# Edge counts of a graph kernel: window of 32 targets with a joined key, in place of 64 targets against all sources

**Trace summary.** How to read it: one execution, slowest core, us unless ns; L and a number is a source line. 1 busy time by engine, 2 the same in 40 slices (tenths; PEclk the granted TensorE clock), 3 DMA queues, 4 the chain that set the end, 5 groups by cost and what they waited for, 6 DMA issues and landing times.

```text
span 1014.5 us, 15078 instructions
## 1 busy us (share of the span) xinstructions
PE 967.5 (95%) x4904; PEld 472.2 (47%) x4904; DVE 669.1 (66%) x1262; ACT 365.7 (36%) x520; POOL 85.2 (8%) x66
## 2 busy tenths in 40 slices
PE   6899999998999799998999899999999999999997
PEld 2444444444555554444444344444444444445443
DVE  5776767664243767999999999999233334542258
ACT  0224344545587442344313322111632231144342
POOL 1000011111011100210211100000400010010000
PEclk9999999999999899999999999999999999999999
DMA  8634443444211115565553155551001003110014
GB/s 276 231 116 132 131 123 114 145 135 126 95 42 43 52 55 195 163 217 191 169 174 102 64 158 146 175 145 53 1 21 42 1 22 114 63 42 1 1 52 154
DMA packets 59445, 108.59 MB, mean 107 GB/s; under 512 B 6497, under 2 KB 6966, under 8 KB 59386
## 3 DMA queue, kind: packets, MB, share of 16 engines
q1 hardware_dynamic: 38522, 68.45, 22.0%
q10 hardware_dynamic: 20864, 39.33, 11.9%
HBM read 95.24 MB, written 12.52 MB: 106 GB/s over the span
## 4 chain that ended last, share of the span: by engine, by line
PE 78%; DVE 14%; DMA 3%; issue 2%; ACT 2%; POOL 1%; DVEq 0%; ACTq 0%; SPq 0%
PE Dp L610 25%; PE Dp L637 23%; PE T L551 11%; PE Dp L512 10%; PE Dp L662 4%; DVE acc L1128 4%; PE T L584 2%; PE T L535 1%; DVE stt L1219 1%; PE Dp L672 1%; DVE Zraw L1238 1%; DVE w L1256 1%; DMA Zraw<-in_basis 1%; DVE mcol L1082 1%; DVE acc L1283 1%
## 5 line engine op out<-in xcount | busy, mean ns | idle before, releaser
L610 PE MATMUL Dp<-W,hT 128*128 128x512 f16 x1320 | 296.9, 381 | 5.9 <-ACT hT L821 4.6
L610 PEld LDWEIGHTS Dp<-W,hT 128*128 128x128 f16 x1320 | 127.0, 98 | 150.9 <-ACT hT L821 6.6
L637 PE MATMUL Dp<-Zraw,A 128*128 128x512 f16 x800 | 173.3, 379 | 0.0
L1128 DVE SCALAR_TENSOR_TENSOR acc<-stage,att,acc 128x512 f32<-128x512 f32 x232 | 168.1, 792 | 1.4 <-DMA stage<-in_basis 1.4
L637 PE MATMUL Dp<-Zraw,AT 128*128 128x512 f16 x600 | 130.8, 379 | 0.5 <-DVE Zraw L1196 0.5
L551 PE MATMUL T<-Zraw,W 128*128 128x512 f32 x240 | 114.6, 615 | 10.8 <-DVE W L1011 8.5
L637 PEld LDWEIGHTS Dp<-Zraw,A 128*128 128x128 f16 x800 | 78.2, 98 | 93.9
L512 PE MATMUL Dp<-Zraw 128*128 x594 | 111.6, 343 | 3.9 <-issue 3.3
L1056 DVE TENSOR_SCALAR Zraw<-hT,w 128x1280 f16 x198 | 102.7, 561 | 0.0
L821 ACT ACTIVATE hT<-T 128x1024 f16<-128x1024 f32 x70 | 71.5, 1021 | 85.0 <-PE T L584 80.1
L1050 DVE SCALAR_TENSOR_TENSOR Zraw<-w,hT 128x256 f16 x99 | 49.8, 503 | 65.4 <-PE Dp L512 46.6
(11 more groups left out here) (158 smaller groups left out, 772.2 us busy)
## 6 DMA issues: line engine op xcount, KB each, us to landing
Zraw<-in_basis SPq DMA_DIRECT2D x120, 256.0 KB, 3.0
stage<-in_basis SPq DMA_DIRECT2D x120, 256.0 KB, 2.9
xres<-w ACTq DMA_DIRECT2D x30, 256.0 KB, 2.0
xr<-xres ACTq DMA_DIRECT2D x30, 256.0 KB, 2.6
wst<-in_Wn ACTq DMA_DIRECT2D x4, 1024.0 KB, 5.6
wst<-in_Ws ACTq DMA_DIRECT2D x4, 1024.0 KB, 5.5
wst<-mixd ACTq DMA_DIRECT2D x4, 1024.0 KB, 5.4
wst<-in_root ACTq DMA_DIRECT2D x3, 1024.0 KB, 6.1
```

The costliest lines, as they stand in the source:

```text
L610: last = nc.tensor.matmul(Dp[:, j, m, :], hT[:, j, hp, k * P:(k + 1) * P], weights_of(u, m)[:, wp, k, :], start=(n == 0), stop=(n == 3 * K ...
L637: last = nc.tensor.matmul(sum_bank(t), a[:, k, ds(t * P, P)], Z[:, r, h, k, :], start=(n == 0), stop=(n == count - 1))
L1128: last = v.scalar_tensor_tensor(part, stage[:, q, :], a, part, ALU.mult, ALU.add)
```

**Starting point.**

| what | value |
|---|---|
| median of 3 runs (lowest, highest) | 1015.59 us (1014.8, 1017.13) |
| profiled execution, its time / its span | 1016.28 us / 1014.5 us |
| PE busy over the span | 967.5 us (95%) |
| VectorE busy over the span | 669.1 us (66%) |
| ScalarE busy over the span | 365.7 us (36%) |
| chain that ended last, PE / VectorE | 78% / 14% |
| same chain, line 512 (the count products) / line 551 (the mixes) | 10% / 11% |

**Task.**

```python
x, src, dst, edge_type_2 = setup_inputs()           # dst sorted, edge_type_2 in {0, 1}
agg = segment_sum(h[src], dst, num_segments=1250)   # layers 0, 1 and 3 (layer 0 scaled by the degrees)
deg = segment_sum(ones_like(dst), dst, 1250)
w = einsum('rb,bio->rio', att, basis)               # layer 2: 30 bases of 512 x 512, two relations
msg = where(edge_type == 0, gate0 * x_j @ w[0], gate1 * x_j @ w[1])
agg = segment_sum(msg, row, 1250)
```

**Change tried.** A window now covers 32 targets (40 windows). The row that was the source is now 128 wide and holds the source modulo 128; the other is a key of 32 targets x 10 source tiles x 2 relations, 640 wide. A pair is four products of 320 columns. The result lies turned, so ScalarE writes it to a buffer B (two blocks of 128 targets); TensorE turns B into A in five groups of four per block, and VectorE adds the two relations of B into AT and adds the identity on its diagonal. The degrees, an accumulated output of ScalarE before, become ten products per block with a column of ones. Of the three or more pairs of a window the first and the last are written out with fixed slots, and a loop with the data's count takes those between, in two slots of its own. The mixes are spread evenly over the windows. The loads of the mixes keep eight slots, four of them now in `stage`. The square root for the degrees moves behind the first dense tile, and its function's table is asked for ahead of that. VectorE's windows are written out, not looped over.

```diff
-WIN = 64
+WIN = 32
+PER = P // WIN
 NWIN = NP // WIN
-OH = 4
+FIXED = 2
+OH = 2 * FIXED
+MORE = 2
 LN_SCALE = 512.0
-MIX_WIN = 5
+KEYS = WIN * REL * NT
+HALF = KEYS // 2
+COUNT_STEPS = ((0,), (1, 2), (3,), (4,))
 MIX_FIRST = 3
...
-        oh_src = zview(2 * NP * 2 * OH)
-        oh_dst = zview(2 * P * 2 * OH)
-        iota_n = hview(2 * NP)
-        code = hview(2 * P)
-        negw = hview(4 * NWIN).bitcast(f32)
+        oh_key = zview(2 * KEYS * 2 * (OH + MORE))
+        oh_lo = zview(2 * P * 2 * (OH + MORE))
+        iota_n = hview(2 * KEYS)
+        wkey = hview(4 * NWIN).bitcast(f32)
...
+        lo_f = typ_i.bitcast(f32)
...
-        zview(4 * NWIN)
-        mix_in = [zview(4 * D).bitcast(f32) for _ in range(MIX_SLOTS)]
+        zview(2 * (2 * NT * D) - (2 * (KEYS + P) * 2 * (OH + MORE) + 5 * 4 * NWIN))
+        B = zview(2 * 2 * NT * REL * P).rearrange("p (j s r c) -> p j s r c", j=2, s=NT, r=REL)
+        mix_in = [stage[:, q, :] for q in range(KT)] + [zview(4 * D).bitcast(f32) for _ in range(MIX_SLOTS - KT)]
...
+        def count_bank(t, g):
+
+            return (T[:, 0, :], Dp[:, 0, 2, :])[(5 * t + g) % 2]
+
+        LAST_BANKS = [Dp[:, 0, 1, :], Dp[:, 1, 1, :], Dp[:, 0, 2, :]]
+        DG = Dp[:, 1, 2, 0:2 * NT]
+
+        def mix_share(w):
+
+            rest = PAIRS * (GROUPS - 1)
+            return (w + 1) * rest // NWIN - w * rest // NWIN
+
+        def groups_done(w):
+
+            rest = PAIRS * (GROUPS - 1)
+            return 1 + (w + 1) * rest // NWIN // PAIRS
...
             word = eng.value_load(tbl[0:1, ds(w, 1)], min_val=0, max_val=(NWIN * CHUNKS // 2 << 16) - 1)
             why = "packed so, from values clamped there"
             first = nc.s_assert_within(eng.snap(word & 255), 0, CHUNKS - 2 * LEAST, skip_runtime_bounds_check_because=why)
-            pairs = nc.s_assert_within(eng.snap((word >> 8) & 255), LEAST, CHUNKS // 2, skip_runtime_bounds_check_because=why)
-            return first, pairs, eng.snap(word >> 16)
+            more = nc.s_assert_within(eng.snap((word >> 8) & 255), LEAST - FIXED, CHUNKS // 2 - FIXED, skip_runtime_bounds_check_because=why)
+            return first, more, eng.snap(word >> 16)
...
-            def pair_product(ready, slot, j, start, stop):
-
-                pe.wait_ge(s_oh, ready)
+            def pair_product(slot, j, start=False, stop=False):
+
                 for q in range(2):
-                    for c in range(0, NP, D):
-                        w = min(D, NP - c)
-                        last = nc.tensor.matmul(Df[:, j, c:c + w], oh_dst[:, ds(slot * (2 * P) + q * P, P)],
-                                                oh_src[:, ds(slot * (2 * NP) + (q * NP + c), w)],
+                    for b in range(2):
+                        last = nc.tensor.matmul(Dp[:, j, b, 0:HALF], oh_lo[:, ds(slot * (2 * P) + q * P, P)],
+                                                oh_key[:, ds(slot * (2 * KEYS) + (q * KEYS + b * HALF), HALF)],
                                                 start=start and q == 0, stop=stop and q == 1)
-                last.then_inc(s_win if stop else s_ohu, 1)
+                return last
             def window(w, j):
-                _, pairs, base = window_range(pe, w)
-                wait(pe, s_wev, w * 2 - 2)
-                pair_product(base + 1, pe.snap(base & (OH - 1)), j, True, False)
-                with pe.Fori(1, pairs - 1) as i:
-                    pair_product(base + i + 1, pe.snap((base + i) & (OH - 1)), j, False, False)
-                pair_product(base + pairs, pe.snap((base + pairs + (OH - 1)) & (OH - 1)), j, False, True)
-                pe.wait_ge(s_win, w + 1)
-                pe.sem_inc(s_ohu, 1)
-
-            def turn_counts(t, g, bank=T[:, 0, :]):
-
-                pe.wait_ge(s_wev, t * 4 + 4)
-                wait(pe, s_ate, t * 3 + g)
-                for q, m in enumerate(range(4 * g, min(4 * g + 4, NT))):
-                    if m == t:
-                        nc.tensor.matmul(bank[:, q * P:(q + 1) * P], ident[:, :], ident[:, :], start=True, stop=False)
-                    for r in range(REL):
-                        last = nc.tensor.matmul(bank[:, q * P:(q + 1) * P],
-                                                A[:, r, ds(t, 1), m * P:(m + 1) * P].rearrange("p a c -> p (a c)"),
-                                                ident[:, :], start=(r == 0 and m != t), stop=(r == REL - 1))
+                _, more, base = window_range(pe, w)
+                wait(pe, s_wev, w - 1)
+                pe.wait_ge(s_oh, FIXED * w + 1)
+                pair_product(FIXED * (w % 2), j, start=True)
+                with pe.Fori(0, more) as i:
+                    pe.wait_ge(s_more, base + i + 1)
+                    pair_product(pe.snap(((base + i) & (MORE - 1)) + OH), j).then_inc(s_moreu, 1)
+                pe.wait_ge(s_oh, FIXED * (w + 1))
+                pair_product(FIXED * (w % 2) + 1, j, stop=True).then_inc(s_win, 1)
+
+            def turn_counts(t, g, bank):
+
+                pe.wait_ge(s_wev, PER * (t + 1))
+                for r in range(REL):
+                    for i in range(2):
+                        last = nc.tensor.matmul(bank[:, (2 * r + i) * P:(2 * r + i + 1) * P], B[:, t % 2, 2 * g + i, r, :],
+                                                ident[:, :], start=True, stop=True)
                 last.then_inc(s_at, 1)
-            pe.sem_inc(s_ohu, OH)
+            def degrees(t):
+
+                pe.wait_ge(s_sum, 2 * t + 2)
+                for m in range(NT):
+                    last = nc.tensor.matmul(DG[:, 2 * t:2 * t + 2], AT[:, m, t * P:(t + 1) * P], onec[:, :],
+                                            start=(m == 0), stop=(m == NT - 1))
+                last.then_inc(s_deg, 1)
+
+            pe.sem_inc(s_moreu, MORE)
             mixed = [0]
             def mix(count):
...
                 mixed[0] += count
             mix(PAIRS)
-            pe.wait_ge(s_const, 9)
+            pe.wait_ge(s_const, 10)
             pe.wait_ge(s_tbl, 1)
-            for t in range(NT):
-                window(2 * t, 0)
-                if t:
-                    turn_counts(t - 1, 0)
-                mix(MIX_WIN - 2)
-                if t:
-                    turn_counts(t - 1, 1)
-                mix(2)
-                window(2 * t + 1, 1)
-                mix(MIX_WIN - 2)
-                if t:
-                    turn_counts(t - 1, 2)
-                mix(2)
-            mix(PAIRS * GROUPS - mixed[0])
-            pe.wait_ge(s_ate, 3 * (NT - 1))
+            for w in range(NWIN):
+                window(w, w % 2)
+                t = w // PER - 1
+                if t >= 0:
+                    for g in COUNT_STEPS[w % PER]:
+                        wait(pe, s_ate, 5 * t + g - 1)
+                        turn_counts(t, g, count_bank(t, g))
+                    if w % PER == 2:
+                        degrees(t)
+                mix(mix_share(w))
+            assert mixed[0] == PAIRS * GROUPS
+            pe.wait_ge(s_ate, 5 * (NT - 1))
             pe.wait_ge(s_mxe, GROUPS)
...
-                    if u == 0 and t < 3:
-                        turn_counts(NT - 1, t, Dp[:, 1, 2, :])
-                    if u == 0 and t == 3:
+                    if u == 0 and t == 0:
+                        degrees(NT - 1)
+                        for g in range(3):
+                            turn_counts(NT - 1, g, LAST_BANKS[g])
+                    if u == 0 and t == 2:
+                        for g in range(3, 5):
+                            pe.wait_ge(s_ate, 5 * (NT - 1) + g - 2)
+                            turn_counts(NT - 1, g, LAST_BANKS[g - 3])
+                    if u == 0 and t == 5:
+                        pe.wait_ge(s_ate, 5 * NT)
                         spread()
...
-            def window_out(w, j, t):
+            def window_out(w):
+
+                t, a = w // PER, (w % PER) * WIN
                 act.wait_ge(s_win, w + 1)
-                for r in range(REL):
-                    nc.scalar.activation(A[WIN * j:WIN * (j + 1), r, ds(t, 1), :],
-                                         Dp[WIN * r:WIN * (r + 1), j, :, :].rearrange("p j d -> p (j d)")[:, 0:NP],
-                                         ACT.Copy, accum_out=dg[WIN * j:WIN * (j + 1), r, ds(t, 1)]).then_inc(s_wev, 1)
-
-            def turned_out(t, g, bank=T[:, 0, :]):
-                act.wait_ge(s_at, t * 3 + (g + 1))
-                n = min(4, NT - 4 * g)
-                nc.scalar.activation(AT[:, 4 * g:4 * g + n, ds(t * P, P)],
-                                     bank[:, 0:n * P].rearrange("p (m c) -> p m c", m=n), ACT.Copy).then_inc(s_ate, 1)
+                if t > 1 and w % PER == 0:
+                    act.wait_ge(s_ate, 5 * (t - 1))
+                    act.wait_ge(s_sum, 2 * (t - 1))
+                nc.scalar.activation(B[:, t % 2, :, :, a:a + WIN].rearrange("p s r (b d) -> p b (s r) d", b=2),
```

(169 more changed lines are left out.)

**Outcome.** The edit saved 3.7% of the run time.

| what | before | after |
|---|---|---|
| median (lowest, highest) | 1016.36 us (1014.8, 1017.91) | 978.3 us (977.54, 980.0) |
| ratio, 95% interval | | 0.963 (0.9611 to 0.965) |
| span of the profiled execution | 1014.5 us | 975.8 us |
| first dense tile of layer 0 starts | 252.58 us | 214.28 us |
| from there to the end | 761.9 us | 761.5 us |

A forecast was written before the change was run, and what follows sets the result against it. The prediction took TensorE to set the pace in the stage of counts, with VectorE or the hand-over eating a good part of its saving; 1015.6 - 14 (stage) - 4 (its end) gave near 998 us, range 978 to 1022.

The forecast's parts named there:

- 980 us if TensorE stays the limit: Stage of counts: if TensorE rather than VectorE stays the limit, the time is 980 us, not 998; no chance given.
- TensorE is the limit, and its net saving is 36 us: Stage of counts: TensorE sets the pace; products save 44 us, degrees add some 8 us, net -36 us.
- VectorE's rows: 130 us, and 12 us for the sums into AT: VectorE in the stage of counts: new 640-wide and 128-wide rows take 130 us, sums for AT add about 12.
- The start of a window costs VectorE 1.47 us: VectorE's 1.47 us standstill, 40 times not 20, costs up to 29 us more; the stage gains only 10 to 15.
- The end of the stage gains 3 to 4 us: Before the first dense tile: the square root moves off the path, which gains 3 to 4 us.
- The way to the slower side: Window start, loop entry and slower 640-wide comparison make VectorE need 6 us a window: 1030 us; chance of slower 0.24.

**Why the prediction had the direction and the limit right, and half the size.**

The forecast was 998 us (18 us faster); measured were 978.3 us (38 us faster), at the very edge of the range. The main cause of the measured outcome: in the stage of counts TensorE sets the pace, before and after, and the change takes some 100,000 columns from it (253,440 to 153,600). The trace has the products busy for 111.6 us before and 74.2 us after, TensorE is 97% busy in both stretches of windows, and up to the first dense tile it is busy 38.35 us less while its idle time stays at 21.0 us, so the stage ends 38.3 us earlier. With 102,400 columns given back as repeated products, and nothing else altered, the kernel took 1019.3 us, about the time of before (1016.3). The prediction named this case beside its forecast: 980 us if TensorE stays the limit.

Step by step:

- *TensorE is the limit, and its net saving is 36 us.* Right in the limit and near in the sum. The terms were 44 us fewer for the products and 8 us more for the degrees, and both were too large, so that their errors partly cancel. At the pace of the chain (30 products of before in 5.42 us, 12 of now in 1.63 us) the products saved about 42 us, an estimate from these two figures; by the busy time of the group, which also counts a tail for each window, it is 37.4 us. The degrees' 90 short products in the stage took 3.5 us, less than half of the forecast; they move 2 columns, and the turns from which the price came move 128. Twelve products of 320 columns take 1.63 us in the chain, 136 ns each. The Trainium skill, in "TensorE: Matmul & The Clock Gate", section "Wait — 56ns, not 53.3ns?", gives columns over 2.4 GHz and about 2.5 ns for a product at the full clock, which would be 135.8 ns; the trace agrees.
- *VectorE's rows: 130 us, and 12 us for the sums into AT.* Right. A pair of rows (0.16 us and 0.36 us from start to start) comes to 125 us for 240 chunks, and the sums took 0.82 and 0.23 us a block, some 10.5 us.
- *The start of a window costs VectorE 1.47 us, 40 times in place of 20, so VectorE needs about 5 us a window and eats a good part of the saving.* This is the step that failed. The 1.47 us were read off a looped window of the kernel before and charged to windows that the change writes out. In the changed kernel the start costs 0.14 us (0.63 us more behind each sum into AT), and a window with its start takes 3.33 us of VectorE, while windows come every 4.6 us (the products of the first begin at 24.6 us, those of the fortieth at 204.4). VectorE has slack: with 228 of its 128-wide rows left out the time was 978.25 us, the same. The trace shows why the price went. The read of the window's word takes 0.31 us in either form. In the looped form it and 12 more register and branch instructions come after the last row of a window, 1.95 us from that row's start to the next row's; written out, the read ends while the rows before still run, and four register instructions follow it. With only VectorE's windows put into a loop the kernel took 995.7 us, 17.4 us more. That this is within 2.3 us of the forecast is in part luck: the standstill at a window's start was there 0.7 us, as a mean of the 17 from 50 to 200 us that end in nothing the profile shows, half of the price that the forecast used; and the forecast also counts a gain at the end of the stage that did not come.
- *The end of the stage gains 3 to 4 us, as the square root leaves the path.* Missed. From the end of the last mix to the first dense tile it was 4.8 us before and 5.2 us after, and the tile itself took 3.68 us in place of 4.44: 0.4 us gained in all. The square root did move, but the fetch of its table (1.28 us) stayed ahead of the first copy that the dense tile needs. With the fetch moved ahead of the last windows as well, the wait fell from 3.05 to 1.68 us and the time stayed at 979.7 us. The first dense tile then took 4.31 us, not 3.68: a stretch of 3.4 us in which TensorE was granted half its clock (1.2 GHz) came at nearly the same time in both kernels, and with the early fetch nearly all of it lay over the tile.
- *The way to the slower side, 6 us a window for VectorE and 1030 us.* It did not happen, but it exists. The new shapes with all windows and pairs in loops and slots from registers took 1062.7 us: 6.2 to 6.6 us a window on VectorE, and from 50 to 230 us TensorE waited for rows 30.2 us. Part of the 84 us above the changed kernel is TensorE's clock, which was 0.92 of full speed from 50 to 200 us, against 1.00. So the fewer columns in the old form made the kernel 46 us slower than before; they are worth 38 us only with the written-out form on both engines. With VectorE's side written out alone it was 1017.7 us. Of the remaining 39 us, 37 lie ahead of the first dense tile: TensorE is idle 26 us longer (8 us more for rows, 7 us more in which it waits for nothing the profile shows, 10 us at the end of its own products before the turns) and busy 11 us longer. What TensorE's loop, its slots and its wait for the end of a window would each cost alone stays open.

The wide windows hid that price. Before, windows came some 11 us apart, with 5.42 us for the 30 products of five pairs; now they come 4.6 us apart, with 1.63 us for 12 products. Anything that an engine pays for each window counts more than twice as much beside that.

**What to carry to other kernels.**

A standstill at the start of an iteration is a price of the form in which the code stands, not of the work: before it is charged to a changed kernel, look whether the change keeps the loop, the register reads and the rotating slots. When a change makes the pieces of work smaller, the fixed price of each decides; here smaller windows in the old form lost 46 us and in the written-out form won 38. And when a wait is taken away ahead of work, that work can come to lie in a stretch at the lower clock, so the change is worth only what ends earlier.

**What the runs showed of the hardware.**

Register work in front of a row costs VectorE time when the sequencer cannot do it while earlier rows run. The same twelve rows of a window, three pairs, took 3.33 us written out and 6.2 to 6.6 us in two nested loops with slots from registers. In the looped form the 640-wide row that follows the first 128-wide one of a pair began 0.40 us after it in an early window (26.02 to 26.42) and 0.28 us after it later (104.15 to 104.43); in the fixed form it is 0.17 us. The Trainium skill, in "Runtime: NRT & Kernel Launch", section "Instruction fetch mechanics", says that a taken branch out of the window of fetched pages holds the engine up, and that this is a reason to write code out. No run here shows such a fetch. On VectorE in the looped kernel the sequencer's next instruction came 0.13 us after a taken branch and 0.03 us after one that was not taken, against 1.3 us of register, branch and read instructions at each start of a window.

TensorE's clock fell for one stretch at the end of the stage, and the early fetch of the table hardly moved it. The granted clock was half of full speed, 1.2 GHz, from 212.7 to 216.1 us in the changed kernel and from 213.0 to 216.4 us with the early table; in both, TensorE had had only short turns to do since the last mix ended (209.1 and 209.7 us). In the kernel before it was 0.51 from 253.1 to 256.5 us, all inside the first dense tile of 4.44 us. What moved was the work: TensorE was busy 2.63 us of the first stretch and all of the second.

```profile
212.70:216.10 3.40, 2.63 (x13) 1.54 (x14) 0.00 (x0) 1.65 (x2) 0.00 (x0) 0.50 0.48 173
```

```profile
213.00:216.40 3.40, 3.40 (x14) 1.47 (x12) 0.00 (x0) 1.02 (x1) 0.00 (x0) 0.50 0.53 198
```
